# An adaLN block on one core: the mixer's per-engine order changed, and the filter's poles summed in one run

**Profiler page.** One profiled execution on the slowest core, in us unless ns is written; L12 is line 12 of the kernel. 1 busy time (PEld: TensorE's weight loads), 2 busy tenths in 40 slices (PEclk: granted clock), 3 DMA queues, 4 the chain that ended last, 5 costly groups with the idle time before them and its releaser, 6 DMA issues.

```text
span 636.0 us, 11061 instructions
## 1 busy us (share of the span) xinstructions
PE 534.3 (84%) x2948; PEld 394.3 (62%) x2948; DVE 438.6 (69%) x1044; ACT 374.5 (59%) x898; POOL 296.6 (47%) x332
## 2 busy tenths in 40 slices
PE   6989999989288888778877774099999999999990
PEld 3544544547277676666665654078888888888870
DVE  3878888512248787888889886357776776777671
ACT  6567787742145454544554433078787787787770
POOL 7445455410025777766677666302234324324324
PEclk9999999989779797999999997589999999999996
DMA  7678677528765545566556542435545545546531
GB/s 198 190 244 280 210 221 230 205 87 270 241 229 119 145 143 166 151 203 179 149 162 159 157 101 87 137 110 175 172 161 188 183 151 188 190 140 199 174 116 33
DMA packets 92177, 108.80 MB, mean 171 GB/s; under 512 B 6273, under 2 KB 75281, under 8 KB 92145
## 3 DMA queue, kind: packets, MB, share of 16 engines
q1 hardware_dynamic: 81200, 84.52, 45.2%
q0 software_dynamic: 6272, 17.08, 7.5%
q10 hardware_dynamic: 4672, 6.82, 3.1%
HBM read 64.74 MB, written 25.76 MB: 142 GB/s over the span
## 4 chain that ended last, share of the span: by engine, by line
PE 52%; DVE 15%; POOL 12%; issue 9%; ACT 5%; DMA 4%; SPq 0%; POOLq 0%; DVEq 0%; ACTq 0%
PE bank L1204 17%; PE bank L1306 14%; PE bank L1138 10%; PE bank L1128 5%; POOL roots L1069 4%; PE bank L1193 4%; ACT cent L630 3%; DVE marks L897 2%; POOL sorted_rows L1077 2%; PE bank L1163 2%; DVE cent L879 2%; DVE rows L881 2%; DVE zT_lo L850 1%; DVE product L883 1%; DVE stats L867 1%
## 5 line engine op out<-in xcount | busy, mean ns | idle before, releaser
L1095 POOL DMA_INDIRECT out<-o_rows,dst x68 | 72.7, 1069 | 153.1 <-DVE dst L976 136.9
L953 DVE TENSOR_TENSOR hid_lo<-hid,hid_hi 128x512 fp32r<-128x512 f32 x136 | 92.9, 691 | 58.4 <-ACT hid_hi L667 34.7
L1138 PE MATMUL bank<-hT,win_taps 128*128 128x512 f32 (+2 forms) x192 | 87.3, 591 | 0.0
L1077 POOL DMA_INDIRECT sorted_rows<-rows,pos x64 | 72.3, 1130 | 23.6 <-issue 23.0
L619 ACT ACTIVATE mlp<-bank 112x512 f32<-112x512 f32 x48 | 28.7, 599 | 84.9 <-PE bank L1204 84.9
L1138 PEld LDWEIGHTS bank<-hT,win_taps 128*128 128x128 f32 x192 | 35.2, 190 | 38.2 <-issue 35.3
L1204 PE MATMUL bank<-zT_hi,w_hi 128*112 128x512 f32 x96 | 42.3, 440 | 19.6 <-issue 14.6
L1204 PE MATMUL bank<-h2T_hi,pick_up 128*128 128x512 f32 x136 | 56.2, 413 | 0.0
L1306 PE MATMUL bank<-hid_hi,pick_down 128*128 128x512 f32 x136 | 53.5, 396 | 0.6 <-DVE hid_lo L953 0.6
L1221 PE MATMUL bank<-l3g,mlp 112*128 112x128 f32 x384 | 50.1, 281 | 0.5 <-DVE mlp L857 0.5
L1221 PEld LDWEIGHTS bank<-l3g,mlp 112*128 112x128 f32 x384 | 45.8, 193 | 3.0 <-DVE mlp L857 1.4
(11 more groups left out here) (170 smaller groups left out, 1355.5 us busy)
## 6 DMA issues: line engine op xcount, KB each, us to landing
rows<-sorted_rows SPq DMA_DIRECT2D x17, 514.0 KB
pick_up<-w_both SPq DMA_DIRECT2D x17, 514.0 KB, 3.0
pick_down<-w_both SPq DMA_DIRECT2D x17, 514.0 KB, 3.1
toep_middle<-filter SPq DMA_DIRECT2D x8, 1024.0 KB, 7.3
toep_front<-filter SPq DMA_DIRECT2D x6, 1024.0 KB, 6.9
rows<-sorted_rows SPq DMA_DIRECT2D x17, 256.0 KB, 3.2
gate_rows<-stage ACTq DMA_DIRECT2D x16, 256.0 KB, 4.4
convolved<-stage SPq DMA_DIRECT2D x16, 256.0 KB, 4.2
```

What stands on the lines that cost most here:

```text
L953: dve.tensor_tensor(ring(hid_lo, k), ring(hid, k), ring(hid_hi, k).bitcast(F32), ALU.subtract).then_inc(S["hid_lo_s"], 1)
L1077: pool.indirect_dma_start(sorted_dram.ap(), bass.IndirectOffsetOnAxis(ap=pos[q % 2][:, j:j + 1], axis=0), rows[q][:, j * ROW:(j + 1) * ROW ...
L1095: pool.indirect_dma_start(out, bass.IndirectOffsetOnAxis(ap=dst[parity][:, j:j + 1], axis=0), o_rows[parity][:, j * P:(j + 1) * P], None). ...
L1138: i = pe.matmul(by_sequence(dst[:, :])[:, :, lag:], win_taps[:, at:at + P], by_sequence(h[:, :])[:, :, 0:length - lag], start=lag == 0, st ...
```

**Timings so far.**

| what | value |
|---|---|
| median of three runs | 636.69 us (636.55 to 638.52) |
| profiled execution, its own time | 637.86 us |
| span of the profiled execution | 636.0 us |
| PE busy | 534.3 us, 84% of the span |
| DVE busy | 438.6 us, 69% |
| ACT busy | 374.5 us, 59% |
| POOL busy | 296.6 us, 47% |
| window 313.2 to 353.7 us: PE, DVE, ACT, POOL busy | 31.13, 35.66, 19.13, 28.26 of 40.50 us |
| window 0 to 46 us: PE busy | 37.47 us |

**Task.**

```python
h = _layernorm(x) * (1 + ca) + sa
# attention part
z = rmsnorm(h, pre_norm_w) @ in_proj_w.T
z_pre = causal_conv3(z) + short_b
x2, x1, v = split(z_pre)
filt = sum(residues * exp(log_poles * t))          # 16 poles
y = (long_conv(x1 * v, filt) + x1 * v * D_skip) * x2
y = y @ out_proj_w.T + h
zm = rmsnorm(y, post_norm_w)
mlp = gelu(zm @ l1_w.T) * (zm @ l2_w.T) @ l3_w.T
x = x + ga * (y + mlp)
# expert part
h2 = _layernorm(x) * (1 + cb) + sb
top1 = argmax(h2 @ gate_w.T)
ffn = relu(h2 @ w1[top1] + b1[top1]) @ w2[top1] + b2[top1] + relu(h2 @ sw1 + sb1) @ sw2 + sb2
out = x + gb * ffn
```

**Change tried.** In the mixer DVE does the low part of z and both halves of x1 with their statistics ahead of h2, gates the first MLP chunk, adds y2, does h2 and the score, and gates the second and third chunk around the marks. The inverse roots of z and of x1 are two instructions on POOL instead of one. l3g is made in the step that uses it. The scatters of a group run one step later, so the mixer has 21 steps instead of 20. ACT forms znorm between the second and third gelu. PE does the counts and the transposes of z ahead of both halves of the projection back. Two weight loads are issued at step 7 instead of step 2, and three loads for group 0 behind the first y and x2 loads. In the setup the diagonals of five poles move from POOL to DVE, PE sums all 16 poles in one run, and DVE writes the filter rows in phase 1's step 1 instead of step 3.

```diff
@@ -304,7 +304,7 @@
         pole_sum = bank[4][:, 0:length]
-        POLES_FIRST = 12
+        POOL_FIRST, POOL_END = 5, 11
 
@@ -327,7 +327,7 @@
                     step(h * 4 + i, i, True)
-            for s in range(NG, NG + 4):
+            for s in range(NG, NG + 5):
                 step(s, s % 4)
@@ -456,18 +456,18 @@
             sp.dma_start(y_now[0][:, :], y_dram.ap()[:, 0:GT]).then_inc(yx2_in[0], 16)
-            load_xin(0, 0)
-            load_ga(0, 0)
-            load_cs(0, 0)
-
             def step(s):
-                if s == 2:
+                if s == 7:
                     sp.dma_start(raw_sb[:, 2 * ff:], raw[:, 2 * ff:]).then_inc(S["ups_in"], 16)
...
                         sp.dma_start(t[(s + 1) % 2][:, :], d.ap()[:, ds((s + 1) * GT, GT)]).then_inc(yx2_in[(s + 1) % 2], 16)
+                if s == 0:
+                    load_xin(0, 0)
+                    load_ga(0, 0)
+                    load_cs(0, 0)
                 if 2 <= s <= NG:
@@ -620,8 +620,14 @@
                     gelu(0)
-                if has(s, 2, loop):
                     gelu(1)
+                if has(s, 1, loop):
+                    wait(act, "trZ", s - 1)
+                    hold(act, "rms2_s", s)
+                    for j in range(TILES):
+                        i = act.activation(znorm[:, j * P:(j + 1) * P], tok(s - 1, j), ACT.Copy, scale=rms2[:, j:j + 1])
+                    i.then_inc(S["znorm_s"], 1)
+                if has(s, 2, loop):
                     gelu(2)
@@ -631,11 +637,6 @@
                 if has(s, 1, loop):
-                    wait(act, "trZ", s - 1)
-                    hold(act, "roots_s", s)
-                    for j in range(TILES):
-                        i = act.activation(znorm[:, j * P:(j + 1) * P], tok(s - 1, j), ACT.Copy, scale=rms2[:, j:j + 1])
-                    i.then_inc(S["znorm_s"], 1)
                     act.wait_ge(S["trZ"], s)
@@ -708,6 +709,8 @@
             dve.tensor_copy(row(1), m[:, 0:P]).then_inc(S["mod01_ready"], 1)
+            for n in range(POOL_END, poles):
+                dve.tensor_scalar(pole_diag[n], ident, C("residues")[:, n:n + 1], None, ALU.mult).then_inc(S["diag_dve"], 1)
 
@@ -832,9 +835,8 @@
                 elif s == 1:
+                    filter_rows()
                     other_modulations()
-                elif s == 3:
-                    filter_rows()
 
@@ -871,6 +873,28 @@
                     dve.tensor_tensor(yx[:, :], y_now[q % 2][:, :], x2_now[q % 2][:, :], ALU.mult).then_inc(S["yx_s"], 1)
+                if has(s, 2, loop):
+                    dve.wait_ge(S["zT_hi"], s - 1)
+                    low_part(zT, bank[1], "zT_lo")
+                if has(s, 3, loop):
+                    if has(s, 7, loop):
+                        dve.wait_ge(sorted_out[1 - q % 2], loaded_all(s - 7, 1 - q % 2))
+                    dve.wait_ge(S["gay_s"], s - 2)
+                    x1_half(0)
+                    x1_half(1).then_inc(S["bn2"], 1)
+                    hold(dve, "bn2", s - 2)
+                    if has(s, 4, loop):
+                        hold(dve, "nmr_s", s - 3)
+                    for j in range(TILES):
+                        i = dve.bn_aggr(mv[:, 2 * j:2 * j + 2], stats[:, 6 * j:6 * j + 6])
+                    i.then_inc(S["mean_s"], 1)
+                    dve.wait_ge(S["mean_s"], s - 2)
+                    dve.tensor_tensor(negm[:, :], mv[:, :].rearrange("p (j k) -> p j k", k=2)[:, :, 0], minus[:, :], ALU.mult).then_inc(S["mvar2"], 1)
+                if has(s, 2, loop):
+                    gated(0)
+                if has(s, 0, loop):
+                    dve.wait_ge(S["outp"], s + 1)
+                    dve.tensor_tensor(group(s), bank[2][:, :], group(s), ALU.add).then_inc(S["y2_s"], 1)
                 if has(s, 4, loop):
@@ -883,14 +907,8 @@
                     dve.reduce_sum(score[:, :], p3, axis=mybir.AxisListType.X).then_inc(S["score_s"], 1)
-                if has(s, 3, loop):
-                    if has(s, 7, loop):
-                        dve.wait_ge(sorted_out[1 - q % 2], loaded_all(s - 7, 1 - q % 2))
-                    dve.wait_ge(S["gay_s"], s - 2)
-                    x1_half(0)
-                if has(s, 2, loop):
-                    dve.wait_ge(S["zT_hi"], s - 1)
-                    low_part(zT, bank[1], "zT_lo")
+                if has(s, 2, loop):
+                    gated(1)
                 if has(s, 4, loop):
@@ -898,16 +916,8 @@
                     dve.scalar_tensor_tensor(row_part(rows[q], ROW, ID, ID + 1)[:, :, 0], e, float(FAR), C("token")[:, ds((s - 4) * TILES, TILES)], ALU.mult, ALU.add)
-                if has(s, 3, loop):
-                    x1_half(1).then_inc(S["bn2"], 1)
-                    hold(dve, "bn2", s - 2)
-                    for j in range(TILES):
-                        i = dve.bn_aggr(mv[:, 2 * j:2 * j + 2], stats[:, 6 * j:6 * j + 6])
-                    i.then_inc(S["mean_s"], 1)
-                    dve.wait_ge(S["mean_s"], s - 2)
-                    dve.tensor_tensor(negm[:, :], mv[:, :].rearrange("p (j k) -> p j k", k=2)[:, :, 0], minus[:, :], ALU.mult).then_inc(S["mvar2"], 1)
-                if has(s, 2, loop):
-                    gated(0)
+                if has(s, 2, loop):
+                    gated(2)
                     dve.wait_ge(ga_in[q % 2], loaded(s - 2, q % 2, 16))
@@ -919,12 +929,6 @@
                     dve.tensor_tensor(base[1 - q % 2][:, :], bank[3][:, TILES:TILES + 1], base[q % 2][:, :], ALU.add).then_inc(S["base_s"], 1)
-                if has(s, 0, loop):
-                    dve.wait_ge(S["outp"], s + 1)
-                    dve.tensor_tensor(group(s), bank[2][:, :], group(s), ALU.add).then_inc(S["y2_s"], 1)
-                if has(s, 2, loop):
-                    gated(1)
-                    gated(2)
 
@@ -1018,7 +1022,7 @@
             hold(pool, "setup_in", 16)
-            pole_columns(0, POLES_FIRST)
+            pole_columns(0, POOL_FIRST)
 
@@ -1047,7 +1051,7 @@
                 if s == 0:
-                    pole_columns(POLES_FIRST, poles)
+                    pole_columns(POOL_FIRST, POOL_END)
 
@@ -1056,35 +1060,32 @@
                     pool.tensor_scalar(rms2, sumsq[:, :], 1.0 / P, RMS_EPS, ALU.mult, ALU.add).then_inc(S["meps2"], 1)
+                    pool.wait_ge(S["meps2"], s)
+                    pool.tensor_tensor(rms2, rms2, half[:, 0:TILES], ALU.pow).then_inc(S["rms2_s"], 1)
                 if has(s, 3, loop):
...
                     pool.tensor_scalar(rstd2, var, 1.0, LN_EPS, ALU.mult, ALU.add).then_inc(S["veps2"], 1)
-                if has(s, 1, loop) or has(s, 3, loop):
-                    pair = roots[:, 0 if has(s, 1, loop) else TILES:2 * TILES if has(s, 3, loop) else TILES]
-                    if has(s, 1, loop):
-                        pool.wait_ge(S["meps2"], s)
-                    if has(s, 3, loop):
-                        pool.wait_ge(S["veps2"], s - 2)
-                    pool.tensor_tensor(pair, pair, half[:, 0:pair.shape[1]], ALU.pow).then_inc(S["roots_s"], 1)
-                if has(s, 3, loop):
-                    pool.wait_ge(S["roots_s"], s)
+                    pool.wait_ge(S["veps2"], s - 2)
+                    pool.tensor_tensor(rstd2, rstd2, half[:, 0:TILES], ALU.pow).then_inc(S["roots_s"], 1)
+                    pool.wait_ge(S["roots_s"], s - 2)
                     pool.tensor_tensor(nmr[:, :], negm[:, :], rstd2, ALU.mult).then_inc(S["nmr_s"], 1)
-                if has(s, 4, loop):
-                    pool.wait_ge(gb_in[q], s * 8 - 8 * q)
-                    hold(pool, "pos_s", s - 3)
-                    for j in range(TILES):
-                        pool.indirect_dma_start(sorted_dram.ap(), bass.IndirectOffsetOnAxis(ap=pos[q % 2][:, j:j + 1], axis=0),
-                                                rows[q][:, j * ROW:(j + 1) * ROW], None).then_inc(sorted_out[q % 2], 16)
-                if has(s, 1, loop):
-                    pool.wait_ge(ga_in[1 - q % 2], loaded(s - 1, 1 - q % 2, 16))
-                    wait(pool, "l3_mm", (s - 1) * SEQ)
+                if has(s, 2, loop):
+                    pool.wait_ge(ga_in[q % 2], loaded(s - 2, q % 2, 16))
+                    wait(pool, "l3_mm", (s - 2) * SEQ)
                     for b in range(SEQ):
-                        ga = mod_tile(ga_rows[1 - q % 2], 0, 1, b)[0:FW, :]
+                        ga = mod_tile(ga_rows[q % 2], 0, 1, b)[0:FW, :]
                         i = pool.tensor_tensor(l3g[:, b * FFC * P:(b + 1) * FFC * P].rearrange("p (n c) -> p n c", c=P),
...
                     i.then_inc(S["l3g_s"], 1)
+                if has(s, 5, loop):
+                    place = (q - 5) % 4
+                    pool.wait_ge(gb_in[place], s * 8 - 8 - 8 * place)
+                    hold(pool, "pos_s", s - 4)
+                    for j in range(TILES):
+                        pool.indirect_dma_start(sorted_dram.ap(), bass.IndirectOffsetOnAxis(ap=pos[1 - q % 2][:, j:j + 1], axis=0),
```

(75 more changed lines are left out.)

**After the run.** The edit cost 2.9% of the run time.

The changed kernel takes 656.43 us (median of four runs, 653.71 to 657.91) against 637.61 us of the kernel before in the same comparison: ratio 1.0287, 95% interval 1.0242 to 1.0332. The prediction was 626 us, faster. The profiled execution of the kernel after has a span of 651.9 us, 15.9 more than before.

A forecast was written before the change was run, and what follows sets the result against it. The prediction took DVE's issue, the partly uncovered return to the projection and part of the l3g hold to bound a mixer step at 12.3 us. Sum: 636.7 - 13 + 5 - 2 - 1, about 626 us, 8 in 10 between 614 and 635.

The forecast's parts named there:

- 13 us off the mixer's steps: Mixer, about 175 to 402 us: 12.3 us a step, 1.0 less, over some 12 full steps and the ramps.
- the old loop: Mixer before: waits from POOL's root to ACT's cent, DVE's h2, marks and statistics, back to the root; 13.34 us a step.
- The new order's own step, 11.2 us without any hold: Mixer step: DVE's about 10.3 us of issue plus the partly uncovered return to the projection gives 11.2 us.
- Part of the hold stays, about 1.1 us a step: Mixer: l3g on POOL falls near h2 and partly holds DVE; 12.3 us a step, between 11.2 without and 13.1 with all.
- PE's return from the last gating to the projection, 3.2 us: Mixer step: return from the second and third gating to the projection, about 3.2 us, partly uncovered by DVE's work.
- Loads were counted as a gain of 1 us and nothing else: Start of the mixer: 1 us gained from fewer loads before the first mixer step.
- POOL needs about 12 us a step: Mixer step: POOL, whose two separate roots cost some 0.4 us more, needs about 12 us.
- The scatters a step later cost 4 to 5 us at the end: Mixer's end: one more 5.68 us group of scatters after the last statistics, experts wait; 4 to 5 us back.
- The start, 3 us: Start: 2 us gained as PE loses its wait for the filter, 1 us from fewer loads before the first mixer step.
- the 2 us of the filter: Start: the filter is ready earlier and PE loses its wait for it, 2 us gained.
- The strongest way to the other side: Mixer: l3g starts with h2, holds DVE its whole length before the last gating; 13.5 us a step, 643 us; slower 0.11.

**Why the prediction was wrong.**

The forecast was 626 us: 13 us off the mixer's steps, 3 off at the start, 5 back at the end. The kernel took 656.43 us, 2.9% slower than before. **The main cause is the mixer's step, 14.2 us instead of 13.0 in the mean (212.45 us for 15 steps, first to last nmr, instead of 194.86). The new order does take the old loop away, but it puts three new costs on the path: l3g on POOL beside h2 on DVE, the loads of y and x2 issued too late, and a projection back at half the clock.** So the term of the sum that failed is the mixer's: 13 us off were forecast, and between the two nmr it is 17.6 us more. The late loads cost most in one step, behind the two weight loads moved to step 7: 21.55 us instead of 14.00. With all three costs taken away and the rest of the new order kept, the kernel took 611.46 us and a step 10.98 us. Nmr is POOL's last instruction on x1's statistics in a step, and yx DVE's first product.

- *The new order's own step, 11.2 us without any hold: right.* The run without the three costs measured 10.98 us from yx to yx in its steadiest stretch, 11.3 from nmr to nmr in the mean of the full steps, and without its 0.72 us of waits DVE's list is 10.26 us long, where the forecast had 10.3. The idea of the change was sound.
- *Part of the hold stays, about 1.1 us a step: right in kind and size, but not in what it costs.* The hold is the time for which DVE's instructions last longer beside POOL's l3g. The forecast took 12.3 us against 11.2. DVE's rows and product, two instructions of h2 of 0.69 us each before, took 1.32 and 1.18 us in the mean, 1.1 us longer together, while marks fell from 1.44 to 0.18 us in the mean. By these rows DVE is held no longer than before; what changed is who waits behind it. PE's wait for marks rose from 5.0 to 21.5 us, and that wait is most of the gap behind which the clock fell. Moving l3g alone, whole, ahead of x1's root put rows and product back at 0.69 us, PE's wait for marks at 6.5 us, the projection's matmuls from 359 to 300 ns in the mean, and the kernel at 644.05 us, 12.4 less. How much of the 12.4 us is the hold itself and how much the clock was not run apart. The Trainium skill, "SBUF — State Buffer", section "Who interferes with whom", says that a DVE instruction with two SBUF inputs contends with a GpSimd instruction that reads SBUF, and one with at most one SBUF input outside the two-port modes does not. The traces agree: rows and product read two tiles of SBUF and were held, and in the run without the three costs the second half of x1, which reads one tile of SBUF and one PSUM bank, kept its 0.42 us beside l3g (307.14 and 307.18 us).
- *PE's return from the last gating to the projection, 3.2 us: this step failed.* The price fits matmuls at the full clock: 24 of them take 2.94 us at 1.00. PE now waits for marks and for the last gating in one stretch, 0.29 us of work in 3.14, and the granted clock fell to 0.50 right behind it; the 24 matmuls of the projection took 5.49 us in one step and 4.24 in the next, where before they took 3.1 in two halves. It lies on DVE's path, since the second half of x1 waits for it (1.61 us in that step). Seven matmuls in the gap whose result is not used, alone, brought the kernel to 641.76 us, 14.7 less, with rows and product still held.
- *Loads were counted as a gain of 1 us and nothing else: this step failed too.* The forecast looked only at fewer loads before the first step. That gain is there: in before the second yx waits 1.92 us for x_now, in after it does not wait. But the forecast put the loads in the steady steps at nothing without a reason. It did not follow SyncE's in-order list: cs waits for h2, h2 moved to the second half of DVE's step, and the next y and x2 stood behind it, issued 4.75 us before use where before it was 9.5. DVE waited 21.4 us for x_now, 9.4 of them at step 8 behind the two weight loads that were moved to step 7. With cs behind y and x2, alone, the kernel took 645.32 us, 11.1 less; with the weight loads back at step 2, alone, 642.79 us, 13.6 less. Either one cures the long step.
- *POOL needs about 12 us a step: wrong, without harm to the sign.* POOL kept up with 10.98 us in the run without the three costs, with l3g in full and 31.90 us busy in 40.00. In before it was busy for 28.26 us in three steps, 9.4 us each. Which rows gave 12 us the forecast does not say.
- *The scatters a step later cost 4 to 5 us at the end: right in kind, a little less in size.* From the last nmr to the experts' first h2T_lo it was 24.7 us instead of 21.1, so 3.6. Three groups of scatters instead of two follow the last nmr, from 404.51 to 420.66 us in after.
- *The start, 3 us: the 2 us of the filter are not seen.* PE's wait of 2.50 us for the filter is gone. But the first yx came at 168.6 to 169.3 us in the four traces of this setup whose pole sum ran in the same slower form as before's first matmuls, against 169.04 before. The first nmr came 1.3 to 2.7 us sooner in them. The 5.3 us between the two profiled kernels are this and about 4 us by which the early matmuls run faster in some executions than in others of the same code. So that the measured start agrees with the forecast in sign is partly luck.

The strongest way to the other side that was named, the hold for l3g's whole length with steps of 13.5 us and 643 us in all, had the sign and one of the three mechanisms. It had the hold in h2 on the path; it had neither the clock nor the loads.

The three costs share one loop. Two of the cures, taken alone, were partly spent on another wait: with y and x2 early DVE's wait for the projection rose from 12.3 to 26.0 us, and with l3g early its wait for x_now rose from 21.4 to 35.0 us. This fits that 12.4, 11.1 and 14.7 us alone, 38.2 in sum, became 45.0 us together; no two of the cures were run as a pair. The costs also feed each other: l3g beside h2 makes the gap ahead of the projection longer. How much of the 18.8 us of slowdown belongs to each can't be said, and any one cure alone leaves the kernel slower than before (ratios 1.0064 to 1.0111).

**What to carry to other kernels.**

When the order inside a step is changed, follow every in-order list anew, the one that only issues loads too: ask for each load which wait stands ahead of it and where in the step that wait is now answered. Merging the short gaps of PE into one long gap ahead of the matmuls that close the loop can cost more than the gaps. Look at which DVE instruction with two SBUF inputs a moved POOL instruction will run beside; and when one cure brings little, look for the wait that grew before it is called useless. When a cure brings much, look at what else it changed: here moving one POOL instruction also gave PE its clock back in part. And before a gain of a few us at the start is booked to a change, compare the same stretch in other executions of the same code.

**What the runs showed of the hardware.**

- Idle stretches of 0.86 and 1.23 us in one step left the granted clock at 1.00; one stretch of 3.14 us with 0.29 us of work, its longest idle part 2.03 us, was followed by 0.50 over the next 5 us. In after the matmuls of the projection took 359 ns in the mean, 281 ns before.
- In a meeting of POOL's l3g and DVE's rows and product both lose: l3g took 2.42 us instead of 1.98, and the two DVE instructions 2.92 instead of 1.38 us together.
- The same 8 and 32 matmuls at 8 to 22 us took 1.99 and 7.17 us in one execution and 3.78 and 9.99 us in another, with the same code up to there.
- A group's scatter of 512 rows occupies POOL for 5.68 us in before, 5.69 in after (404.51 to 410.20):

```profile
404.51 1.06 POOL L1087 DMA_INDIRECT sorted_rows<-rows,pos  x1 [0.58 <-issue]
...
410.20 0.96 POOL L1087 DMA_INDIRECT sorted_rows<-rows,pos  x1 [0.30 <-issue]
...
419.70 0.96 POOL L1087 DMA_INDIRECT sorted_rows<-rows,pos  x1 [0.30 <-issue]
```
